# Unit-matrix products on TensorE ahead of and between the first score products of three attentions

## What was changed

TensorE's program gets a helper that multiplies the unit matrix by itself into bank 7, a result that nothing reads (the first weighing starts that bank anew). Forty such products stand ahead of the first wait of the stage, and six behind each of the 14 leading pairs of maxima: 124 in each attention, 372 in all. They wait for nothing.

```diff
     LEAD = CHUNKS // 2 + CHUNKS // 4 + 2
+    FIRST_IDLE, PAIR_IDLE = 40, 6
...
+            def idle_products(count):
+
+                for _ in range(count):
+                    nc.tensor.matmul(ps[:, OUT_BANK, 0:P], ident[:], ident[:], start=True, stop=True)
+
+            idle_products(FIRST_IDLE)
             pe.wait_ge(values_cleared, 2)
             for k in range(LEAD):
                 max_scores(k)
+                idle_products(PAIR_IDLE)
```

## What the kernel has to compute

```
scores = einsum('bsnd,btnd->bnst', q4, k4) * scale      # 4 sequences, 16 heads, 512 x 512
probs  = softmax(scores, axis=-1)
out    = einsum('bnst,btnd->bsnd', probs, v4)
...
x = layernorm(x + attn(x)); x = layernorm(x + xattn(x, ctx)); x = layernorm(x + ffn(x))      # layer 0
x = layernorm(x + attn(x)); x = layernorm(x + xattn(x, ctx, mask)); x = layernorm(x + ffn(x)) # layer 1
```

## Baseline

| what | value |
|---|---|
| time, median of 3 runs | 2011.78 us (2007.99 to 2031.47) |
| the profiled execution's own time | 2021.44 us |
| span of its trace | 2019.7 us |
| PE, DVE, ACT busy, share of the span | 76%, 57%, 43% |
| mean granted TensorE clock | 0.866 |

### Profiler output for the unedited kernel

How to read it: one execution, slowest core, us unless ns; L and a number is a source line. 1 busy time by engine, 2 the same in 40 slices (tenths; PEclk the granted TensorE clock), 3 DMA queues, 4 the chain that set the end, 5 groups by cost and what they waited for, 6 DMA issues and landing times. The chain is left out here.

```text
span 2019.7 us, 26665 instructions
## 1 busy us (share of the span) xinstructions
PE 1537.0 (76%) x9178; PEld 983.1 (49%) x9178; DVE 1154.1 (57%) x2219; ACT 875.4 (43%) x1114; POOL 266.1 (13%) x293
## 2 busy tenths in 40 slices
PE   7936888637888856999267539999860599999993
PEld 4622333212333525888133213333440599999993
DVE  3637888538887123111286547777112577777774
ACT  2202777313777321111243205666421466666661
POOL 0010000010000002444000010000006022212221
PEclk9976999876999687999678658999765799999997
DMA  7553331153331053775500142321033777777763
GB/s 233 217 181 64 74 70 33 43 139 58 64 64 33 14 208 107 178 190 140 136 0 31 63 93 49 62 50 33 6 131 123 211 218 214 210 214 202 215 184 94
DMA packets 197365, 234.79 MB, mean 116 GB/s; under 512 B 27154, under 2 KB 143508, under 8 KB 197268
## 3 DMA queue, kind: packets, MB, share of 16 engines
q1 hardware_dynamic: 180900, 212.83, 37.1%
q0 software_dynamic: 14304, 18.65, 5.5%
q10 hardware_dynamic: 2064, 2.10, 0.3%
HBM read 169.11 MB, written 64.01 MB: 115 GB/s over the span
## 5 line engine op out<-in xcount | busy, mean ns | idle before, releaser
L1906 PE MATMUL mx_ps<-mx_x_hi,mx_up_hi 128*128 128x256 f32 x736 | 206.7, 281 | 12.0 <-DVE mx_x_lo L2005 12.0
L1906 PE MATMUL mx_ps<-mx_x_lo,mx_up_hi 128*128 128x256 f32 x736 | 206.5, 281 | 0.0
L1906 PE MATMUL mx_ps<-mx_x_hi,mx_up_lo 128*128 128x256 f32 x736 | 206.5, 281 | 0.0
L825 DVE CUSTOM_DVE_ANT_0 x1a_masked<-x1a_ps,mask_q 128x512 f32<-128x512 f32 x256 | 166.5, 688 | 63.5 <-PE x1a_ps L711 62.8
L828 DVE TENSOR_REDUCE x0a_shift<-x0a_ps 128x1 fp32r<-128x512 f32 x256 | 164.7, 685 | 33.9 <-PE x0a_ps L711 25.2
L828 DVE TENSOR_REDUCE l0a_shift<-l0a_ps 128x1 fp32r<-128x512 f32 x256 | 164.7, 685 | 33.8 <-PE l0a_ps L711 24.9
L798 ACT ACTIVATE x1a_probs<-x1a_ps 128x1024 f32<-128x1024 f32 x128 | 124.4, 1022 | 106.0 <-PE x1a_ps L729 105.9
L798 ACT ACTIVATE l0a_probs<-l0a_ps 128x1024 f32<-128x1024 f32 x128 | 123.9, 1022 | 98.4 <-PE l0a_ps L723 95.8
L798 ACT ACTIVATE x0a_probs<-x0a_ps 128x1024 f32<-128x1024 f32 x128 | 123.9, 1023 | 70.0 <-PE x0a_ps L723 67.4
L1906 PEld LDWEIGHTS mx_ps<-mx_x_hi,mx_up_hi 128*128 128x128 f32 x736 | 139.5, 190 | 12.4 <-issue 12.4
L1997 DVE TENSOR_TENSOR mx_up_lo<-mx_staged,mx_up_hi 128x1024 fp32r<-128x1024 f32 x92 | 112.1, 1219 | 51.5 <-ACT mx_up_hi L1948 50.6
(11 more groups left out here) (343 smaller groups left out, 2928.9 us busy)
## 6 DMA issues: line engine op xcount, KB each, us to landing
mx_staged<-in_L_ffn_gate_up_w SPq DMA_DIRECT2D x184, 256.0 KB, 4.1
mx_staged<-in_L_ffn_down_w SPq DMA_DIRECT2D x46, 512.0 KB, 5.6
ee_up<-in_L_ffn_w SPq DMA_DIRECT2D x32, 512.0 KB, 4.9
x_k<-pr_x_hi SPq DMA_DIRECT2D x32, 256.0 KB
ee_down<-in_L_ffn_w SPq DMA_DIRECT2D x16, 512.0 KB, 3.9
l0a_q<-q_parts SPq DMA_DIRECT2D x32, 192.0 KB, 4.7
l0a_k<-l_k SPq DMA_DIRECT2D x32, 192.0 KB, 5.3
x0a_q<-q_parts SPq DMA_DIRECT2D x32, 192.0 KB, 4.7
```

Source lines behind the costliest of these rows:

```text
L825: nc.vector.tensor_tensor_reduce(masked[:, j], ps[:, bank], masks[0][:, sc], 1.0, LEAST, ALU.add, ALU.max, largest[:, m:m + 1]).then_inc(m ...
L1906: last = nc.tensor.matmul(ps[:, 2 * (pair % 2) + which, f * SLOTS:(f + 1) * SLOTS], w[:, par, pair, k, which, cols], x[:, par, k], start=( ...
```

## A guess before measuring

It took the cold clock at the head of the steps to be on the path, and TensorE to pace the lead after the change. -14.3 + 8.4 + 1.6 gains some 4 us (0.2%): 2008 us, range 1998 to 2020.

## On the chip

The changed kernel took 2040.15 us (median of 16 runs, 2034.03 to 2046.21), the kernel before 2019.87 us in as many runs (2007.99 to 2032.76): 1.01 of before, 95% interval 1.0075 to 1.0125. It is 20 us slower.

What follows compares the result with a forecast made beforehand.

Steps and rivals of the forecast that it cites:

- x1a: Attention x1a: cold stretch costs about 6.5 us, steps of 5.6 us become 3.3; lead about 1 us less.
- The cold steps and their price: First steps of each attention: low clock on the path costs about 3.9 us in l0a and x0a, 6.5 in x1a.
- If the clock is up when the steps begin, 14.3 us are gained.: Start of the steps in all three attentions: a clock already up there removes the cold stretch, gaining 14.3 us.
- The one danger that it named: Leading pairs: 48-row products between unit products hold the clock at 0.50, adding about 90 us, for 2100 us; 5%.
- the forecast of +1.3, +1.3 and -1.0 us: Leads of l0a, x0a, x1a: six products make a pair 1.75 us, set by TensorE; plus 1.6 us in sum.
- The forty ahead: Start of each attention: forty products take 11.1 us where heads need 8.1 to 8.6; 2.8 us late each, 8.4 in all.

Runs made afterwards that it cites:

- the second of the change: The changed kernel run once more, unaltered, for a second trace, timed beside the kernel before: 1.0089 of before (1.0061 to 1.0117).

## Review

### Why the prediction was wrong

The prediction gave 2008 us, 0.2% faster, with at most 2020 us; the kernel took 2040.15 us and is 1.0% slower (0.75 to 1.25%).

**Main cause.** In the three attentions together the change costs 14.1 us in the traces. Forty unit products ahead of the first wait make the first maxima 2.8, 3.3 and 2.3 us later. Six behind each leading pair make TensorE the pace of the lead, which takes 27.8 us instead of 23.9 in l0a and x0a, and 1.4 us more in x1a. What they were to buy, a clock that is up in the steps, was lost in l0a and x0a within 4 us of the first step: there the steps took 0.9 and 2.2 us longer instead of 3.2 to 3.6 us less (184.6 to 185.0 us in the traces where the clock held, against 188.2). Only x1a gained, 6.7 us in its steps. Behind the attentions another 6.7 us were added, whose cause stays open.

The runs bear this out. With 28 and 4 products instead of 40 and 6 the kernel ran at 0.9923 of before instead of 1.01. With the waits of the first two steps filled and the lead as long as in the change, it ran at 1.0019. The forty alone ran at 0.9989 and the six behind each pair alone at 1.0059, so the six cost most; beside them the forty are not shown to be free.

**The cold steps and their price: right.** The forecast was that a step in the low clock takes 4.26 us against 2.88 in l0a and x0a, and 5.6 against 3.3 in x1a, together 3.9, 3.9 and 6.5 us. Where the clock held the steps became 3.2 to 3.6 us shorter in l0a and x0a and 6.7 us in x1a.

**The step that failed: "If the clock is up when the steps begin, 14.3 us are gained."** The prediction took the clock at the start for the clock of the steps. The one danger that it named was that the clock would be held down in the lead; in all traces with both sorts of products that did not happen. It fell just behind the lead, in l0a and x0a of both traces of the change. There TensorE waits 0.41 and 0.87 us for a reduction in the first two steps, before the weighings fill it, and is busy 1.81 of 3.00 us. The clock came back only after 14 and 17 us, in which TensorE was 97 to 99% busy with attention products. That turned -3.9 us each into +0.9 and +2.2: 11 us of the miss. Filling those waits with unit products kept the clock at 1.00 and took 4.0 and 6.0 us off the stages. But the waits don't settle it alone: with the six behind each pair alone, x0a had the same waits and kept its clock. What decides between the two outcomes stays open. The Trainium skill, "TensorE: Matmul & The Clock Gate", section "A second HAM failure mode: psum-queue depth-cycling", tells of a bf16 kernel whose frequent short idles between groups of products made the clock go down and up; by that case the first steps had to be looked at as well. The traces here agree in part: the clock fell after waits of 0.41 and 0.87 us in four attentions of the changed kernel, and stayed up after the same waits in the one just told. The Trainium skill, "TensorE: Matmul & The Clock Gate", section "What's actually happening", says that the gate's activity window runs freely and isn't tied to the kernel's start; that would fit the same waits ending in either state, and no run here tests it.

**A term left out: the turns between unit products and products for the maxima.** Six unit products were priced at 1.3 us, 0.22 us each from transposes at 0.11 us a record, and a pair with them at 1.75 us. The record's price was right: 12 records last 1.60 us and 8 last 1.16, which is 0.11 us for each further one, or 0.22 us a product. What was missing is a fixed 0.2 us a pair for the first and last of each group, so that a pair took 1.97 us. In 14 pairs that is 3 us an attention. Against the forecast of +1.3, +1.3 and -1.0 us the leads changed by +3.9, +3.9 and +1.4, 8 us of the miss. The -1.0 was itself off by half a us: 14 pairs at 1.75 instead of 1.86 us are 1.5 us less.

**The forty ahead: right.** 11.1 us were forecast and 11.10 us measured; the later first maxima cost 2.8, 3.3 and 2.3 us, 8.4 in all as forecast. What the forecast lacked is that a warm start shortens the first pairs; with the forty alone the whole kernel was no slower than before (0.9964 to 1.0014).

**x1a: partly right.** In the traces of the change its clock held and it gained 3 us. With the products in x1a alone the clock fell for 6.8 us and the gain was gone (261.8 us against 261.6).

**What stays open.** Some 6.7 us of the difference between the two traces lie behind x1a: in the residual stage there the clock is at 0.50 for the first 34 us instead of 19. Its products took 55 to 56 us in all five traces with unit products behind the leading pairs of all three attentions (six or four), and 48 us in the three others. The stage of the same kind behind x0a shows both lengths whatever the kernel: its products took 55 us in the trace of the kernel before and in the first of the change, and 48 us in the second of the change. Whether the change causes the longer one behind x1a was not settled. The starting point was also low: 2011.78 us from three runs, 2019.87 us from sixteen, which is 8 of the 32 us between forecast and measurement.

### What to carry to other kernels

Look up the waits of the stretch that the filler hands over to, not only of the one that it fills: a clock that is up at the handover can be gone 4 us later. Count the filler as ordinary work. Once it makes TensorE the pace of the stretch (1.97 us a pair where the reductions need 1.29), each further product is paid in full, and each turn between filler and work costs too. A smaller dose (28 ahead and four behind each pair, 1.51 us a pair) kept the clock up through the lead and made it 2.3 us or more shorter than without any filler; no run combined it with filled waits in the steps. A kernel whose runs spread over 25 us can't be judged from three of them.

### What was not expected of the hardware

- The clock came back after very different times. It rose about 4 us after full 128x128 float32 products began (l0a with the change: from 143.8, up at about 148). At the head of the steps it stayed at 0.50 for 14 and 17 us with TensorE 97 to 99% busy with products of 48 and 49 rows and weighings of 32 columns; with 28 and 4 unit products the same steps, 100% busy, had it back after 3.4 us. So the kind of product does not explain it by itself, and the cause stays open.
- A busy share that holds the clock need not be one that raised it: in the later steps it stays at 1.00 for over 150 us with TensorE busy 85% of the time (128.27 of 150.00 us, 200 to 350 in l0a) and waits of 0.41 us among the products; before the change it stayed at 0.50 for 13 us at 92% (11.99 of 13.00 us).
- Plain float32 unit products leave two records each, and in a stream one record starts every 0.11 us at the full clock, as the transposes do; at a change between them and the 48-row products some 0.2 us a group come on top.
